# Normalised rows for the residual on ScalarE instead of GpSimd, and the bias sum ahead of the middle norm

## The chip, the cores and the metric

The kernel runs on one core of a Trainium2 chip. The metric is device time of one execution in microseconds (us). Before the change three runs gave 1512.48 us as their median, 1510.82 at the fastest and 1519.61 at the slowest. All data is float32.

The engines are named as the profile names them: PE is TensorE, DVE is VectorE, ACT is ScalarE, POOL is GpSimd, and SP is the engine that issues most DMAs. Each executes its own instructions in order; they meet only at semaphores.

## The reference, cut to what matters

There are 16 sequences ("batches" below) of 512 tokens with 256 channels. The block does, with `ln` a layer norm without weights:

```
a = ln(x)                                  # first norm of the block
n = ln(a) * ln1_w + ln1_b                  # norm of the RWKV layer
a2 = a + time_mix(n) @ w_output            # k, v, r products, WKV recurrence, sigmoid gate
a3 = a2 + channel_mix(ln(a2) * ln2_w + ln2_b)      # a "middle" norm
x = x + a3
x = x + experts(ln(x)) + bias              # only the first 1024 tokens go to experts
x = x + gated_recurrence(ln(x))            # convolution, two gates, linear recurrence
x = x + experts(ln(x)) + bias
```

The routing of the experts covers 1024 tokens, which are batches 0 and 1. For batches 2 to 15 the expert layers leave only the sum of `bias`.

The row `a = ln(x)` is needed in full as the first summand of `a2`. With m the mean and r = 1/sqrt(variance + eps) of a row it is (x - m) * r. The change is about who computes it.

## The kernel before, in words

**Turns.** The work is written out by hand as turns -1 to 16, one function per engine and turn. In turn i batch i goes through its time mix, batch i-1 through its channel mix, and, from turn 4 on, one or more batches through the gated recurrence (index p, in an order of their own). Turns 4 to 8 and 13 to 16 also carry tiles of the experts, marked by the places a, x, b, c, d, e. Turns 9 to 12 have functions of their own: turn 9 merges the output of the first expert layer (`turn_ahead`, on POOL and DVE; ACT and PE use the general turn), turn 10 starts two recurrences (`double_turn`), turn 11 (`turn_behind`) starts the second expert layer, and turn 12 is `turn_after`.

**The path of a batch b.** In turn b-1 DVE takes the statistics of its rows (`stats_in(b)`, L1775 to L1781; it first waits until the kept rows of batch b-1 are there, L1777, as it overwrites their mean). POOL raises the variances to the power -0.5 (`norm1`, L486) and makes the normalised rows `xhat` with four TENSOR_SCALAR instructions (L490). PE transposes them (L1264, `transposes_in`), ACT applies weight and offset (L753), DVE mixes with the shifted rows (L1784, L1791, `mix_first`), and PE makes keys, values and receptances (L1269). ACT takes these out of PSUM: `keys_out` L771, `values_out` L776, `receptances_out` L781. DVE's `weights_of` (L1819 to L1831), ACT's exponentials (L785, L789), DVE's `sums` (L1836 to L1844), ACT's inverse (L793, L795) and DVE's `gated` (L1855, L1857) lead to PE's `outputs` (L1282 on `wo`). DVE's `residual_mid` (L1862) adds the kept rows `y` to it, in place, and takes the statistics of the middle norm. POOL's `norm2` scales them to `xhat`, PE transposes them (`transposes_mid`), and in the next turn the channel mix follows: `channel_key` (L1275), ACT's `relu_of` (L803) and `square_of` (L807), `channel_value` (L1351).

**The kept rows.** `keep1(b)` writes `y` = a on POOL, four TENSOR_SCALAR instructions of 128x256 at L490, and then, for b of 2 and up, adds `bias` to the batch's rows (L511, one TENSOR_TENSOR of 128x1024). It is the last thing that POOL does in turn b-1. `keep2(b)` (L524), behind `norm2(b)`, adds `y` with the time mix in it to the rows.

**POOL's queue** in a general turn i is: next gather of expert rows, `keep3` (a second bias sum, L543), `norm1(i+1)`, gathers, `gated_input` (L550), `scaled_input` (L556), `norm2(i)`, `keep2(i)`, `norm3` of the next recurrence, `mean_power`, `residual` (L566), `keep1(i+1)`. In turn 2 `scatter_tokens` (16 indirect DMAs) stands ahead of `norm2(2)`. Turn 3 begins with `norm_power(0)` (L580), which DVE needs for the experts' rows. Turn 9 begins with `norm1(10)`, then `keep3` and 16 indirect DMAs (`picking`, L600), then `gated_input(5)`, `scaled_input(5)`, `norm2(9)`, and ends with `norm3` of two batches and `keep1(10)`.

**DVE's queue** in turn 9 is: `mix_second(8)`, `stats_in(10)`, `weights_of(9)`, `convolve(5)`, `sums(9)`, `quotient(9)`, `gated(9)`, `scales(5)`, `mix_first(10)`, `residual_mid(9)`, `recur(5)` and on. In most other turns `stats_in(i+1)` comes behind `sums(i)`.

**ACT's queue** at the start of a turn is `keys_out`, `values_out`, a table load, `receptances_out`, then, as far as the turn has them, the second half of an expert tile's GELU (`gelu_of(a, 1)`, L878), `conv_in` (L822, L824), and `relu_of`, `relu_of`, `square_of` of the channel mix. In turn 0 two multiplications of weights follow `receptances_out`, and in turns 11 and 12 a table load and `decays` (L849) do.

Of the kernel before, what the change touches and what calls it, by code (L numbers as in the profile page):

```python
# [119 lines left out]
def hybrid_kernel(nc, x, vecs, bias_row, gamma_row, w_key, w_value, w_recept, w_output, f_w_key, f_w_recept,  # L120
                  f_w_value, w_r_t, w_i_t, w_out_t, expert_weights, expert_indices, w1, w2, out):
    ctx = ExitStack()
    with ctx:
# [88 lines left out]
        gw_whole = space[:, DC * FF:DC * FF + 2 * DC * D].rearrange("p (g c n) -> p g c n", g=2, c=DC)  # L212
        ssq = sb("ssq", [P, TC])
# [74 lines left out]
        ev3 = steps("ev3", numbered("x", DC) + numbered("c", DC), B)  # L288
        keep_y = steps("keep_y", numbered("y", TC), B)
# [170 lines left out]
        def _(pool):  # L460
# [42 lines left out]
            def keep1(b):  # L503
                await_step(pool, zsum, b - 1, "z")
                await_step(pool, plus_z, b - 1, "z")
                await_step(pool, hat2, b - 1, f"h{TC - 1}")
                await_apart(pool, hat1.sem, hat1.count(b, f"h{TC - 1}"))
                scale_rows(y, rows_of(b), 0, 0, keep_y)
                if b >= NB:
                    pool.wait_ge(keep_y.sem, keep_y.count(b, f"y{TC - 1}"))  # L510
                    pool.tensor_tensor(rows_of(b), rows_of(b), wide(bias, TC), ALU.add).then_inc(plus_bias.sem, 1)  # L511
# [97 lines left out]
            def turn(i):  # L609
# [24 lines left out]
                if mixes(i):  # L634
                    norm2(i)
                    keep2(i)
# [6 lines left out]
                if mixes(i + 1):  # L643
                    if i == 1:
                        pool.wait_ge(weights_loaded, 13 * 16)
                    keep1(i + 1)

            def turn_ahead(i, p):
                norm1(i + 1)
                keep3(p)  # L650
                for b in range(NB):
                    picking(0, b)
                gated_input(p)
                scaled_input(p)
                norm2(i)
                keep2(i)
                mean_power(p)
                residual(p)
                norm3(p + 1)
                norm3(p + 2)  # L660
                keep1(i + 1)

            def double_turn(i, p, q):
                norm1(i + 1)
                gated_input(p)
                scaled_input(p)
                norm2(i)
                keep2(i)
                mean_power(p)
                residual(p)  # L670
                keep1(i + 1)

            def turn_behind(i, q, p):
                gated_input(q)
                scaled_input(q)
                norm1(i + 1)
                mean_power(q)
                residual(q)
                norm_power(1)
                norm3(p)  # L680
                keep3(p)
                norm2(i)
                gather(NT)
                keep2(i)
                gather(NT + 1)
                keep1(i + 1)

            def turn_after(i, p, q):
# [7 lines left out]
                next_gather(i, "b")  # L696
                norm2(i)
# [41 lines left out]
        def _(act):  # L739
# [22 lines left out]
            def norm_mid(b):  # L762
                act.wait_ge(tr_mid.sem, tr_mid.count(b, "t"))
                await_step(act, mix1, b + 1, "r1")
                norm_out(xn, "ln2_w", "ln2_b", ev2)

# [123 lines left out]
            def later_turn(i):  # L890
# [13 lines left out]
                if now:  # L904
                    receptances_out(i)
                if a is not None:
# [87 lines left out]
            def early_turn(i):  # L994
# [10 lines left out]
                if now:  # L1005
                    receptances_out(i)
                if i == 0:
# [43 lines left out]
            def double_turn(i, p, q):  # L1051
# [4 lines left out]
                conv_in(p)  # L1056
                relu_of(i - 1, 0)
# [28 lines left out]
            def turn_behind(i, q, p):  # L1086
# [5 lines left out]
                receptances_out(i)  # L1092
                nc.scalar.preload_act_table_set(LOG_EXP)
# [25 lines left out]
            def turn_after(i, p, q):  # L1119
# [6 lines left out]
                receptances_out(i)  # L1126
                nc.scalar.preload_act_table_set(LOG_EXP)
# [1100 lines left out]
```

## Time and profile before

| | |
|---|---|
| median of three runs | 1512.48 us |
| the profiled execution: its own time | 1512.5 us |
| its span, first to last instruction | 1510.5 us |
| mean granted PE clock | 0.936 of full speed |
| PE busy | 1273.7 us, 84% of the span |
| PE weight loads busy | 1020.7 us, 68% |
| DVE busy | 980.1 us, 65% |
| ACT busy | 739.0 us, 49% |
| POOL busy | 682.6 us, 45% |
| DMA, mean | 91 GB/s |

The profiled execution lies at the median; what its time has beyond the span (2.0 us) is the launch and the end of the program. Busy shares are means over turns with different limits, so the sections below read single turns. PE's share counts an instruction from start to its modelled end, at whatever clock was granted.

### The profile page before, as it was taken

To read this page: it belongs to the slowest core of one execution; us is meant where nothing else is said; L and a number is where in the kernel's file an instruction comes from. 1 tells how busy PE (TensorE), PEld (TensorE's weight loads), DVE (VectorE), ACT (ScalarE), POOL (GpSimd) and SP (SyncE) were. 2 spreads that over 40 slices of the span, in tenths; PEclk is the share of its full clock that TensorE was granted. 3 is DMA by queue.
4 is the path that set the end of the run, shared out by engine and by line. 5 is a ranking of instruction groups with operands and counts; after the bars stand their busy time and mean duration, and the time that the engine had idled before them with its cause. 6 is when DMAs were issued, how large, how long until landed. Compare 5 with 4: busy or idle time off the path is not lost. (4 is left out here: it accounts for less than half of the span.)

```text
span 1510.5 us, 16980 instructions
## 1 busy us (share of the span) xinstructions
PE 1273.7 (84%) x6050; PEld 1020.7 (68%) x6050; DVE 980.1 (65%) x1486; ACT 739.0 (49%) x1120; POOL 682.6 (45%) x519
## 2 busy tenths in 40 slices
PE   3398779999999999999987677788989999899871
PEld 1276557777877777788756555576777787788661
DVE  6777773667667576665989787863765557353732
ACT  2363343473645547355645453644463554536550
POOL 5324543436243553633867465644337055143204
PEclk9699989999999999999999899998999999999986
DMA  5000033424334352432111002022434434333143
GB/s 162 14 15 1 14 91 104 161 67 154 116 101 122 106 161 79 150 96 91 53 35 42 1 0 84 8 91 94 153 99 140 137 111 143 126 103 100 63 146 101
DMA packets 98371, 137.27 MB, mean 91 GB/s; under 512 B 9000, under 2 KB 83752, under 8 KB 98280
## 3 DMA queue, kind: packets, MB, share of 16 engines
q1 hardware_dynamic: 87408, 119.93, 24.9%
q0 software_dynamic: 4256, 10.24, 2.5%
q10 hardware_dynamic: 6624, 6.03, 1.2%
q8 instruction: 48, 0.79, 0.2%
q14 instruction: 35, 0.29, 0.1%
HBM read 119.64 MB, written 16.54 MB: 90 GB/s over the span
## 5 line engine op out<-in xcount | busy, mean ns | idle before, releaser
L486 POOL TENSOR_TENSOR rstd<-varis,half_neg 128x4 f32<-128x4 f32 (+1 forms) x48 | 83.7, 1743 | 463.9 <-DVE varis L1780 278.5
L1351 PE MATMUL psum<-fwv,hid 128*128 128x256 f32 x1024 | 243.7, 384 | 12.6 <-ACT hid L807 12.5
L1351 PEld LDWEIGHTS psum<-fwv,hid 128*128 128x128 f32 x1024 | 196.2, 192 | 46.0 <-ACT hid L807 15.8
L1390 PEld LDWEIGHTS psum<-xst,ew 128*128 128x128 f32 x1472 | 180.0, 195 | 33.2 <-ACT xst L872 15.5
L1390 PE MATMUL psum<-xst,ew 128*128 128x128 f32 x1472 | 184.7, 280 | 17.5 <-ACT xst L872 11.0
L1398 PE MATMUL psum<-ew,hidt 128*128 128x256 f32 x736 | 169.6, 384 | 4.9 <-ACT hidt L878 4.9
L1398 PEld LDWEIGHTS psum<-ew,hidt 128*128 128x128 f32 x736 | 140.9, 192 | 30.0 <-ACT hidt L878 6.4
L1264 PE MATMUL psum<-ident,xhat 128*128 128x128 f32 x376 | 55.4, 296 | 90.2 <-POOL xhat L490 82.9
L591 POOL DMA_INDIRECT xs<-xf_rows,token_of_slot x46 | 62.1, 1351 | 121.1 <-PE psum L1378 108.5
L1282 PE MATMUL psum<-wo,dec 128*128 128x256 f32 x256 | 81.7, 489 | 41.7 <-ACT xn L753 23.0
L1264 PEld LDWEIGHTS psum<-ident,xhat 128*128 128x128 f32 x376 | 47.3, 153 | 98.8 <-issue 73.9
L878 ACT ACTIVATE hidt<-psum 128x512 f32<-128x512 f32 x92 | 54.9, 597 | 113.2 <-PE psum L1390 112.8
L803 ACT ACTIVATE hid<-psum 128x512 f32<-128x512 f32 x128 | 75.0, 597 | 63.9 <-PE psum L1275 63.3
L1282 PEld LDWEIGHTS psum<-wo,dec 128*128 128x128 f32 x256 | 63.2, 252 | 58.1 <-ACT xn L753 29.7
L490 POOL TENSOR_SCALAR xhat<-rows_ring,negmean,rstd 128x256 f32<-128x256 f32 x112 | 95.0, 859 | 8.5 <-POOL rstd L486 7.5
L1275 PE MATMUL psum<-xfk_hi,fwk_hi 128*128 128x512 f32 x256 | 95.7, 455 | 0.8 <-issue 0.8
L753 ACT ACTIVATE xn<-psum,vec 128x512 f32<-128x512 f32 x64 | 46.1, 771 | 102.3 <-PE psum L1264 102.3
L1791 DVE SCALAR_TENSOR_TENSOR timely<-dec,vec,xn 128x512 f32<-128x512 f32 x96 | 93.1, 1037 | 0.6
L886 ACT ACTIVATE ys<-psum 128x256 f32<-128x256 f32 x46 | 17.7, 384 | 153.0 <-PE psum L1398 153.0
L1836 DVE TENSOR_TENSOR_SCAN timely<-dec 128x512 f32<-128x512 f32 x32 | 37.4, 1211 | 81.3 <-ACT dec L789 81.3
L1855 DVE SCALAR_TENSOR_TENSOR timely<-timely 128x1024 f32<-128x1024 f32 x16 | 19.7, 1234 | 107.7 <-ACT timely L795 107.7
L1275 PE MATMUL psum<-parts,fwk_hi 128*128 128x512 f32 x256 | 81.2, 398 | 0.0
(220 smaller groups left out, 2795.2 us busy)
## 6 DMA issues: line engine op xcount, KB each, us to landing
ew<-in_w SPq DMA_DIRECT2D x92, 1024.0 KB, 5.0
rows_ring<-in_x SPq DMA_DIRECT2D x14, 512.0 KB, 5.1
out<-rows_ring SPq DMA_DIRECT2D x14, 512.0 KB, 7.7
ys_rows<-ys ACTq DMA_DIRECT2D x46, 128.0 KB
xf_rows<-ew SPq DMA_DIRECT2D x2, 1024.0 KB, 4.4
xf<-in_x SPq DMA_DIRECT2D x2, 512.0 KB, 4.8
space<-in_f_w_key SPq DMA_DIRECT2D x1, 1024.0 KB, 7.9
fwv<-in_f_w_value SPq DMA_DIRECT2D x1, 1024.0 KB, 10.7
```

Of the source, the lines that this page charges most:

```text
L486: pool.tensor_tensor(dst, src, half_neg[:, 0:src.shape[1]], ALU.pow).then_inc(done, 1)
L490: pool.tensor_scalar(dst[:, c, :], src[:, c, :], negmean[n][:, c:c + 1], rstd[n][:, col0 + c:col0 + c + 1], ALU.add, ALU.mult).then_inc(st ...
L591: pool.indirect_dma_start(out=xs[n % 2][:], out_offset=None, in_=xf_rows, in_offset=bass.IndirectOffsetOnAxis(ap=token_of_slot[:, t:t + 1] ...
L803: nc.scalar.activation(hid[:, j % NHID, :], ring[f"f{j}"], ACT.Relu).then_inc(relu.sem, 1)
L878: nc.scalar.activation(hidt[:, 4 * half_no:4 * half_no + 4, :].rearrange("p j n -> p (j n)"), bank_e, ACT.Gelu).then_inc(gelu.sem, 1)
L1264: last = nc.tensor.transpose(bank_t[:, c, k * P:(k + 1) * P], src[:, k, c * P:(c + 1) * P], ident[:])
L1275: last = nc.tensor.matmul(dst, w[a][:, c, m * P:(m + 1) * P], src[b][:, c, :], start=n == 0, stop=n == len(terms) - 1)
L1282: last = nc.tensor.matmul(dst[:, k, :], src[:, c, k * P:(k + 1) * P], w[:, c, :], start=c == 0, stop=c == chunks - 1)
L1351: last = nc.tensor.matmul(rows4[:, k, :], hid[:, j % NHID, k * P:(k + 1) * P], fwv[:, j, :], start=j == 0 and k % 2 == 0, stop=j == FC - 1 ...
L1390: last = nc.tensor.matmul(bank_e[:, j * P:(j + 1) * P], ew1[:, c, at:at + P], xst[:, c, :], start=c == 0, stop=c == DC - 1)
L1398: last = nc.tensor.matmul(bank_e[:, 0:D], hidt[:, j, :], ew2[:, j, :], start=j == 0, stop=j == FC - 1)
L1791: nc.vector.scalar_tensor_tensor(dst[:, c, :], diff[:, c, :], col(m, c), xn[:, c, 0:T], ALU.mult, ALU.add).then_inc(st.sem, 1)
```

## The change

ACT makes the kept rows `y` in place of POOL, as x * r + (-m * r) with a scale and a bias for each row. POOL makes the four products -m * r of a batch (`keep_bias`, 128x4) where `keep1` stood. ACT's new `rows_kept(i)` stands behind `receptances_out(i)` of turn i; in turn 10 it stands behind `conv_in(6)`. POOL's bias sum (L511 before) moves from the end of turn b-1 to turn b, right ahead of `norm2(b)`. The waits on the earlier readers of `y` move to ACT.

```diff
             def keep1(b):
-                await_step(pool, zsum, b - 1, "z")
-                await_step(pool, plus_z, b - 1, "z")
-                await_step(pool, hat2, b - 1, f"h{TC - 1}")
-                await_apart(pool, hat1.sem, hat1.count(b, f"h{TC - 1}"))
-                scale_rows(y, rows_of(b), 0, 0, keep_y)
+                pool.wait_ge(hat1.sem, hat1.count(b, "pow"))
+                pool.tensor_tensor(keep_bias[:], negmean[0][:, 0:TC], rstd[0][:, 0:TC], ALU.mult).then_inc(keep_scales.sem, 1)
+
+            def keep_bias_rows(b):
                 if b >= NB:
+                    if b == NB:
+                        pool.wait_ge(weights_loaded, 13 * 16)
                     pool.wait_ge(keep_y.sem, keep_y.count(b, f"y{TC - 1}"))
                     pool.tensor_tensor(rows_of(b), rows_of(b), wide(bias, TC), ALU.add).then_inc(plus_bias.sem, 1)
...
                 if mixes(i):
+                    keep_bias_rows(i)
                     norm2(i)
                     keep2(i)
...
                 if mixes(i + 1):
-                    if i == 1:
-                        pool.wait_ge(weights_loaded, 13 * 16)
                     keep1(i + 1)
...
+            def rows_kept(b):
+
+                await_step(act, zsum, b - 1, "z")
+                await_step(act, plus_z, b - 1, "z")
+                await_step(act, hat2, b - 1, f"h{TC - 1}")
+                act.wait_ge(keep_scales.sem, keep_scales.count(b, "b"))
+                for c in range(TC):
+                    nc.scalar.activation(y[:, c, :], rows_of(b)[:, c, :], ACT.Identity, bias=keep_bias[:, c:c + 1],
+                                         scale=rstd[0][:, c:c + 1]).then_inc(keep_y.sem, 1)
...
                 if now:
                     receptances_out(i)
+                    rows_kept(i)
                 if a is not None:
                     gelu_of(a, 1)
...
                 receptances_out(i)
                 conv_in(p)
+                rows_kept(i)
                 relu_of(i - 1, 0)
...
                 receptances_out(i)
+                rows_kept(i)
                 nc.scalar.preload_act_table_set(LOG_EXP)
                 decays(q)
...
```

`keep_bias_rows(i)` is put ahead of `norm2(i)` in the functions of turns 9 to 12 as well, and `rows_kept(i)` into each of ACT's turn functions.

## Rows read from the trace of the kernel before

**Rows 1.** Busy time by window: bounds, length, engines (instructions), PE clock, DMA.

```profile
278.00:723.00 445.00, 425.07 (x2161) 349.91 (x2160) 289.68 (x423) 239.77 (x370) 191.18 (x147) 0.98 0.36 115
723.00:779.00 56.00, 50.18 (x207) 38.39 (x206) 51.05 (x68) 34.90 (x47) 48.94 (x35) 0.94 0.20 59
779.00:858.00 79.00, 57.99 (x240) 44.06 (x239) 74.11 (x116) 40.23 (x60) 49.30 (x31) 0.92 0.07 21
```

**Rows 2.** Groups by line and form, POOL: kept rows; busy us, mean ns, idle before.

```profile
L490 POOL TENSOR_SCALAR y<-rows_ring,negmean,rstd 128x256 f32<-128x256 f32 x56 | 77.8, 1402 | 0.5 <-POOL xf L524 0.3 <-POOL rows_ring L524 0.2
```

**Rows 3.** Groups by line and form, ACT: two copies, one with scale and bias columns.

```profile
L824 ACT ACTIVATE space<-psum,vec 128x512 f32<-128x512 f32 x28 | 20.3, 787 | 0.0
L771 ACT ACTIVATE timely<-psum 128x512 f32<-128x512 f32 x32 | 17.8, 596 | 14.0 <-PE psum L1269 8.8 <-ACT ys L886 5.2
L886 ACT ACTIVATE ys<-psum 128x256 f32<-128x256 f32 x46 | 17.7, 384 | 153.0 <-PE psum L1398 153.0
```

**Rows 4.** Timeline of turn 7: start us, us, instruction [idle before <- releaser].

```profile
553.77 0.60 ACT L781 ACTIVATE timely<-psum 128x512 f32<-128x512 f32 x1 [1.12 <-PE psum L1269]
555.55 0.60 ACT L878 ACTIVATE hidt<-psum 128x512 f32<-128x512 f32 x1 [1.19 <-PE psum L1390]
...
608.54 1.89 POOL L486 TENSOR_TENSOR rstd<-varis,half_neg 128x4 f32<-128x4 f32 x1 [5.99 <-DVE varis L1772]
...
618.04 1.04 PE L1264 MATMUL psum<-ident,xhat 128*128 128x128 f32 x8
```

**Rows 5.** Timeline of turn 0, DVE and PE.

```profile
45.76 2.34 DVE L1836 TENSOR_TENSOR_SCAN timely<-dec 128x512 f32<-128x512 f32 x2 [0.18 <-ACT dec L789]
...
60.94 6.45 PE L1282 MATMUL psum<-wo,dec 128*128 128x256 f32 x16 [5.02 <-DVE dec L1857]
```

**Rows 6.** Timeline of turns 2 and 3, DVE, POOL and PE.

```profile
141.77 4.54 DVE L1819 TENSOR_TENSOR_SCAN timely<-decay,timely 128x512 f32<-128x512 f32 x2
...
189.15 1.05 POOL L486 TENSOR_TENSOR rstd<-varis,half_neg 128x4 f32<-128x4 f32 x1
192.74 1.94 PE L1264 MATMUL psum<-ident,xhat 128*128 128x128 f32 x8 [12.21 <-POOL xhat L490]
...
199.86 3.25 DVE L1798 TENSOR_TENSOR parts<-dec,xfk_hi 128x1024 fp32r<-128x1024 f32 x1
...
218.91 0.69 PE L1378 MATMUL psum<-ident,xs 128*128 128x128 f32 x2 [6.11 <-DMA xs<-xf_rows,token_of_slot]
```

**Rows 7.** Timeline of turn 9, DVE, POOL, ACT and PE.

```profile
728.40 1.41 DVE L1765 BATCH_NORM_STATS2 stats<-rows_ring 128x6 f32<-128x256 f32 x4 [0.53 <-POOL y L490]
...
730.95 2.33 DVE L1819 TENSOR_TENSOR_SCAN timely<-decay,timely 128x512 f32<-128x512 f32 x2
...
728.38 2.35 POOL L511 TENSOR_TENSOR rows_ring<-rows_ring,bias 128x1024 f32<-128x1024 f32 x1
...
730.81 0.60 ACT L781 ACTIVATE timely<-psum 128x512 f32<-128x512 f32 x1 [0.93 <-PE psum L1269]
...
774.17 1.89 POOL L486 TENSOR_TENSOR rstd<-varis,half_neg 128x4 f32<-128x4 f32 x1 [1.19 <-DVE varis L1772]
...
778.58 1.06 PE L1264 MATMUL psum<-ident,xhat 128*128 128x128 f32 x8 [1.39 <-POOL xhat L490]
```

**Rows 8.** Timeline of turn 10, POOL, ACT and PE.

```profile
807.22 6.65 POOL L490 TENSOR_SCALAR hidt<-xf,negmean,rstd 128x256 f32<-128x256 f32 x4 [0.20 <-issue]
...
807.43 0.60 ACT L803 ACTIVATE hid<-psum 128x512 f32<-128x512 f32 x1
...
813.46 1.89 PE L1351 MATMUL psum<-fwv,hid 128*128 128x256 f32 x8
...
857.60 1.94 PE L1264 MATMUL psum<-ident,xhat 128*128 128x128 f32 x8 [8.98 <-POOL xhat L490]
```

**Rows 9.** Timeline of turn 12, ACT.

```profile
973.36 1.06 ACT L855 ACTIVATE space<-space 128x1024 f32<-128x1024 f32 x1 [1.59 <-DVE space L1913]
```

**Rows 10.** Busy time by window, just behind a PE wait of 4 us in turn 9.

```profile
761.40:765.00 3.60, 3.59 (x9) 2.88 (x10) 3.53 (x5) 2.98 (x4) 3.27 (x2) 0.50 0.25 73
```

More of the change, by code:

```diff
@@ L212, in hybrid_kernel @@
         gw_whole = space[:, DC * FF:DC * FF + 2 * DC * D].rearrange("p (g c n) -> p g c n", g=2, c=DC)
+        keep_bias = sb("keep_bias", [P, TC])
         ssq = sb("ssq", [P, TC])
@@ L288, in hybrid_kernel @@
         ev3 = steps("ev3", numbered("x", DC) + numbered("c", DC), B)
+        keep_scales = steps("keep_scales", ["b"], B)
         keep_y = steps("keep_y", numbered("y", TC), B)
@@ L654, in turn_ahead @@
                 scaled_input(p)
+                keep_bias_rows(i)
                 norm2(i)
@@ L666, in double_turn @@
                 scaled_input(p)
+                keep_bias_rows(i)
                 norm2(i)
@@ L681, in turn_behind @@
                 keep3(p)
+                keep_bias_rows(i)
                 norm2(i)
@@ L696, in turn_after @@
                 next_gather(i, "b")
+                keep_bias_rows(i)
                 norm2(i)
@@ L1092, in turn_behind @@
                 receptances_out(i)
+                rows_kept(i)
                 nc.scalar.preload_act_table_set(LOG_EXP)
@@ L1126, in turn_after @@
                 receptances_out(i)
+                rows_kept(i)
                 nc.scalar.preload_act_table_set(LOG_EXP)
```

## The prediction

> **What bounds the kernel now.** I first cut the span into windows at the turns. In turns 4 to 8 PE is busy 425.07 of 445 us; in turn 9 it is busy 50.18 of 56, with DVE at 51.05 and POOL at 48.94, and in turn 10 57.99 of 79, with DVE at 74.11 [rows 1]. So the general turns are bound by PE, and turns 9 and 10 by a chain that runs through DVE and POOL. Next I read the groups of POOL and ACT for the price of what moves [rows 2, 3], and then, turn by turn, PE's waits and what each engine did just ahead of them [rows 4 to 9]. In the order of the queues the change touches three places: behind the receptances on ACT, ahead of the middle norm on POOL, and the moment at which DVE may take the next statistics.
>
> **What the parts cost.** POOL's four instructions for the kept rows take 1402 ns each on average, 5.6 us a batch [rows 2]. On ACT a 128x512 instruction with scale and bias columns takes 787 ns; from 512 to 256 columns a copy falls from 596 to 384, so the new ones should take 787 - 212 = 575 ns. Neighbours overlap a little, so I take 2.0 us for the four (bounds 1.8 and 2.3, the sum without overlap) [rows 3]. POOL's new product on 128x4 has no row. Its nearest is the power on 128x4, 1.05 us [rows 6]; a product is simpler, and I take 0.4 (bounds 0.1 and 1.05). The bias sum costs 2.35 us where nothing disturbs it [rows 7].
>
> **General turns (4 to 8, 13 to 15): nothing.** Turn 7 stands for all. ACT ends the receptances at 554.37, is then idle 1.19 us and runs a GELU half, which would come about 0.9 late; the convolution and first relus slide by at most 2.0, and PE has over 3 us of other matmuls queued between each of them and its reader. The bias sum goes into the 5.99 us in which POOL waits for DVE ahead of norm2. There it can also hold DVE up while it mixes, some 2.2 us by the scan below; the middle norm's rows were ready near 613, and PE takes them at 618.04, so 5 us cover that [rows 4]. If that cover were gone, each of these eight turns would cost up to 2.4. What the kept rows leave free at the end of POOL's turn buys nothing, as POOL is idle there soon after. The product of the scales is ready ten microseconds before ACT asks for it.
>
> **Turn 0: +2.0.** DVE's sums waited 0.18 us for ACT's decay exponentials, and PE then waits 5.02 for what comes of them [rows 5]. ACT has no gap from the receptances to there, so the 2.0 go through.
>
> **Turns 2 and 3: +2.35 - 1.0 - 2.1 = -0.75.** In turn 2 POOL comes to norm2 without any idle time, behind 16 scatters, while PE waits 12.21 us [rows 6]: the bias sum adds its 2.35 in full. Leaving its old place helps DVE. Two scans took 4.54 us beside it, against 2.33 undisturbed [rows 6, 7], so DVE gains 2.2. ACT's own 2.0 is late next, so I let 1.0 of it through (bounds 0 and 2.2). In turn 3 the stretched VectorE instruction of 3.25 us, which ran while the bias sum did, gives back about as much, 2.1. It stands ahead of the experts' rows, for whose first gather PE waits 6.11 us [rows 6], so that counts in full (bounds 0 and 2.2).
>
> **Turn 9: +8.8.** Here stats_in(10) is ahead of weights_of(9) in DVE's queue, and it waits for the kept rows of batch 9. Before, POOL had them just in time: DVE waited 0.53 us and began at 728.40 [rows 7]. Now ACT can start them only behind the last receptance, at 731.41, and is done at 733.4. DVE starts its statistics and everything behind them (weights, convolution, sums) 5.1 us later. POOL's norm1(10) needs those statistics, and behind it stand 16 gathers, two products of the recurrence and norm2(9), ahead of which POOL waited only 1.19 us. The bias sum is now in that queue too: 5.1 + 2.35 - 1.19 = 6.3 us at PE, which already waits 1.39 us for these rows [rows 7].
>
> Then there is the lock. Three POOL operations on 128x1024 now stand in a row (L550, L556, the bias sum) while DVE, late as well, mixes six pieces with two inputs each. Each can hold DVE for 2.2 us. Whether DVE is through before they begin turns on about a microsecond; I add 2.5 (bounds 0 and 5). PE waits in new places, ahead of the gate products too, and its clock falls: behind a wait of about 4 us the granted clock was 0.50, against 0.98 over turns 4 to 8 [rows 10, 1]. That is one of the things that would make DVE late enough to collide.
>
> The Trainium skill (SBUF — State Buffer, "Who interferes with whom") says that a VectorE instruction with two SBUF inputs and a GpSimd instruction that reads SBUF exclude each other for a whole instruction. By that rule the trace agrees for the bias sum (2.2 us lost on a scan). Applied to the four kept-row instructions too it would hand DVE up to 2 us a batch back, and turn 11 would come out 2 us shorter, which is that turn's lower bound below.
>
> **Turn 10: +7.9.** The product of the scales of batch 10 stands on POOL behind norm3 of two batches, which ends at 807.22 + 6.65 = 813.87. ACT would be free for rows_kept(10) at 807.43, where its first relu ran before [rows 8]. It now waits until 814.3, works until 816.3, and the relu and square for PE's first channel value come near 818.0. PE stood there at 813.46 without waiting [rows 8]: +4.6. It then runs eight matmuls at half the clock, which took 1.89, so another 1.7. Queued behind the waiting ACT instruction are the relus, the receptance, the exponentials and the gates of the recurrence; all of the turn's later chain hangs on them. Of the 6.3 I let 0.8 vanish in slack between the gates and DVE's mix. At the end of the turn PE waits 8.98 us for the middle norm's rows [rows 8], so DVE's and POOL's chain counts fully, and the bias sum now follows L556 while DVE mixes: +2.35. Together 7.9 (bounds 4.6 and 10).
>
> **Turns 11 and 12: -0.3 and +0.9.** In turn 11 POOL's first product used to start when the bias sum ended; now it starts when ACT is ready, but collides with DVE a few microseconds sooner instead. I take -0.3 (bounds -2 and +2.4). In turn 12 ACT's decays come 2.0 later; ACT was idle 1.59 us behind them, but waiting for DVE's product of these very decays [rows 9]. DVE had about 1.1 to spare: +0.9 (bounds 0.4 and 2.0). The tail, turn 16, has no kept rows.
>
> **Sum.** 2.0 - 0.75 + 8.8 + 7.9 - 0.3 + 0.9 = +18.6 on a span of 1510.5; with the 2.0 around it the time is 1531.1, and I say 1531. The profiled execution, 1512.5, is at the median of the runs shown, so nothing is to be corrected. The low bounds together make +9, 1521.5, the high ones +30, 1543.
>
> **Rivals.** *The waits without the locks.* DVE passes before POOL's three operations in turn 9 and turn 10: 18.6 - 2.5 - 2.35 = +13.8, 1526. For it speaks that in turn 9 six pieces take about 4 us, and POOL arrives about as late as DVE does. Chance 0.22.
>
> *The lock goes against DVE each time.* If POOL's three operations in turn 9 let DVE through one piece at a time, that turn costs 5 instead of 2.5, and turns 10 and 11 reach their upper bounds: 2.5 + 2.1 + 2.7 more, 1538. Chance 0.13. The Trainium skill's rule named above (SBUF — State Buffer) has it that whichever of the two starts first keeps the port; the trace alone has to say which one that is.
>
> *Not slower than before.* The one mechanism: DVE's stretches beside POOL's bias sum were what held the chains, and ACT's new work falls into idle time. The places are turns 2, 3 and 11, with 2.2 each; it decides if the statistics of turn 9 and the product of turn 10 come in time, that is, if ACT waits under a microsecond there. Then the sum is 2.0 + 2.35 - 6.6 = -2.3, 1510. For it: ACT is busy only half the time, POOL loses 84 us of work, and POOL's rows are what PE waits for at 192.74, 778.58 and 857.60 [rows 6 to 8]. Against it: the order of DVE's queue in turn 9 and of POOL's in turn 10. Chance 0.15. To be faster by over 1% it would need 15 us, which no PE wait named here could give without the others moving too.
>
> **Numbers.** About 1% is what a measurement of this kernel can tell from no change: 15.1 us, or above 1527.6 and below 1497.4. The forecast (1531, its own range 1524 to 1536) has 0.45, the rivals 0.22, 0.13 and 0.15, and 0.05 is left for what I don't see. Slower by over 1%: 0.8 of the forecast, all of the second rival, a quarter of the first and some of the rest, 0.57. Faster by over 1%: 0.05. Within 1%: 0.38. The range takes in the locks' upper bound and some of the third rival: 1511 to 1541.
>
> **What would show it.** Right: in turn 9 DVE's statistics wait about 5 us for ACT's kept rows, and PE's transposes of the middle norm wait longer than 1.39; in turn 10 ACT idles some 7 us on POOL's product ahead of rows_kept(10), and PE waits over 4 ahead of a channel value; the turns from 4 to 8 keep their length, 445 us for five; POOL reaches norm2(2) still without idle time. Wrong: four ACT instructions above 2.3 us in sum, or slots of DVE's mix stretched by 2 us in the general turns with PE waiting behind them, or turns 9 and 10 that have not grown.

## The result, and the profile after

The changed kernel takes 1535.16 us (median of four runs, 1530.33 to 1535.99), beside 1511.65 for the kernel before on the same chip: ratio 1.0138, 95% interval 1.0103 to 1.0172. Run again on another occasion (first experiment below) it took 1532.31 (1529.58 to 1533.34), ratio 1.0135, interval 1.0116 to 1.0153. It is slower by over 1%; the forecast was 1531 and slower. The profiled execution took 1530.33 us, with a span of 1527.8; it is the fastest of the first four.

Start with the groups by line and form of the changed kernel: engine, operation, tiles and shape, count, then busy us in sum, mean ns of one, and idle time before them with its releaser.

```profile
L780 ACT ACTIVATE y<-rows_ring,keep_bias,rstd 128x256 f32<-128x256 f32 x56 | 28.9, 590 | 7.2 <-POOL keep_bias L507 7.2
L507 POOL TENSOR_TENSOR keep_bias<-negmean,rstd 128x4 f32<-128x4 f32 x16 | 7.8, 485 | 0.0
L514 POOL TENSOR_TENSOR rows_ring<-rows_ring,bias 128x1024 f32<-128x1024 f32 x14 | 37.9, 2708 | 0.1
L1812 DVE SCALAR_TENSOR_TENSOR timely<-dec,vec,xn 128x512 f32<-128x512 f32 x96 | 114.4, 1259 | 0.6
```

The prices of single instructions came out as taken: ScalarE's kept rows last 590 ns each, four in 2.08 us, and the product of the scales 0.49 on average. All of ScalarE's waiting for the product, 7.2 us, happens once. VectorE's mix on its 96 pieces grew from 93.1 us in the kernel before to 114.4: that is the first sign of where GpSimd's moved sum goes. Most of that growth is in turns where it costs nothing. In each of turns 4 to 8, 13 and 14 the mix of six pieces went from about 6.16 us to about 8.29, and no wait of TensorE stands behind it. The timeline rows of turn 8, first of the kernel before, then of the changed one:

```profile
687.83 6.15 DVE L1791 SCALAR_TENSOR_TENSOR timely<-dec,vec,xn 128x512 f32<-128x512 f32 x6
```

```profile
687.38 8.28 DVE L1812 SCALAR_TENSOR_TENSOR timely<-dec,vec,xn 128x512 f32<-128x512 f32 x6
```

Next, the windows of the changed kernel that hold the same work as those of [rows 1] (busy us of PE, PEld, DVE, ACT and POOL with counts, clock, DMA share, GB/s), and a short one in turn 10. TensorE begins turn 4 and turn 9 some 2 us earlier here than in the kernel before, so the first two windows begin that much earlier:

```profile
275.80:720.90 445.10, 425.29 (x2159) 350.01 (x2158) 294.64 (x423) 248.39 (x390) 166.00 (x132) 0.98 0.36 115
720.90:787.80 66.90, 52.35 (x206) 39.69 (x205) 55.79 (x68) 36.74 (x51) 45.29 (x33) 0.89 0.17 49
787.80:876.60 88.80, 64.21 (x242) 48.69 (x241) 69.81 (x114) 42.02 (x64) 38.84 (x28) 0.83 0.06 18
828.60:833.00 4.40, 4.37 (x10) 3.53 (x11) 2.43 (x12) 4.37 (x6) 1.64 (x1) 0.50 0.27 84
```

The general turns 4 to 8 kept their length (445.1 us for 445.0) and clock. Turn 9 grew from 56.0 to 66.9 us and turn 10 from 79.0 to 88.8. In them the clock fell from 0.94 and 0.92 to 0.89 and 0.83, and GpSimd is busy for less time in stretches that grew: the time is in waits.

Turn 9 in the timeline of the changed kernel (start, duration, instruction, idle before and its releaser), rows that answer to [rows 7]:

```profile
731.37 1.41 DVE L1786 BATCH_NORM_STATS2 stats<-rows_ring 128x6 f32<-128x256 f32 x4 [5.79 <-ACT y L780]
733.86 2.49 POOL L488 TENSOR_TENSOR rstd<-varis,half_neg 128x8 f32<-128x8 f32 x1 [12.20 <-DVE varis L1801]
767.81 10.76 DVE L1812 SCALAR_TENSOR_TENSOR timely<-dec,vec,xn 128x512 f32<-128x512 f32 x6
770.06 2.39 POOL L553 TENSOR_TENSOR space<-space 128x1024 f32<-128x1024 f32 x1
772.60 2.65 POOL L559 TENSOR_TENSOR space<-space 128x1024 f32<-128x1024 f32 x1
775.21 2.80 POOL L514 TENSOR_TENSOR rows_ring<-rows_ring,bias 128x1024 f32<-128x1024 f32 x1
782.02 1.89 POOL L488 TENSOR_TENSOR rstd<-varis,half_neg 128x4 f32<-128x4 f32 x1 [4.00 <-DVE varis L1793]
787.39 1.94 PE L1285 MATMUL psum<-ident,xhat 128*128 128x128 f32 x8 [6.54 <-POOL xhat L492]
```

VectorE waits 5.79 us for ScalarE's kept rows; before, it waited 0.53 for GpSimd's. Then its mix of six pieces takes 10.76 us, under three GpSimd operations on 128x1024. At norm2 GpSimd waits 4.00 us for VectorE instead of 1.19. TensorE's wait for the middle rows grows from 1.39 to 6.54. In the kernel before the mix took 6.53, and one GpSimd product fell into it, 3.6 us behind its start:

```profile
764.19 6.53 DVE L1791 SCALAR_TENSOR_TENSOR timely<-dec,vec,xn 128x512 f32<-128x512 f32 x6
767.78 2.39 POOL L550 TENSOR_TENSOR space<-space 128x1024 f32<-128x1024 f32 x1
```

Turn 10, rows that answer to [rows 8]:

```profile
817.67 6.64 POOL L492 TENSOR_SCALAR hidt<-xf,negmean,rstd 128x256 f32<-128x256 f32 x4 [0.20 <-issue]
824.28 0.63 POOL L507 TENSOR_TENSOR keep_bias<-negmean,rstd 128x4 f32<-128x4 f32 x1
825.02 2.08 ACT L780 ACTIVATE y<-rows_ring,keep_bias,rstd 128x256 f32<-128x256 f32 x4 [7.25 <-POOL keep_bias L507]
828.63 3.78 PE L1372 MATMUL psum<-fwv,hid 128*128 128x256 f32 x8 [4.54 <-ACT hid L823]
857.22 8.34 DVE L1812 SCALAR_TENSOR_TENSOR timely<-dec,vec,xn 128x512 f32<-128x512 f32 x6
869.02 1.86 POOL L488 TENSOR_TENSOR rstd<-varis,half_neg 128x4 f32<-128x4 f32 x1 [5.99 <-DVE varis L1793]
876.18 1.94 PE L1285 MATMUL psum<-ident,xhat 128*128 128x128 f32 x8 [7.46 <-POOL xhat L492]
```

The product of the scales stands behind a norm that lasts 6.64 us; ScalarE waits 7.25 for it, TensorE 4.54 for ScalarE, and its eight matmuls then take 3.78 us instead of 1.89, at a granted clock of 0.50, the lower of its levels, 1.2 GHz (last window above). At the end the mix is stretched as well, from 6.15 to 8.34. In the kernel before it was:

```profile
840.19 6.15 DVE L1791 SCALAR_TENSOR_TENSOR timely<-dec,vec,xn 128x512 f32<-128x512 f32 x6
```

To see what each turn costs, I compare the starts of the same matmuls, transposes of the norms, in two kernels, and take the growth of the difference over each turn. In the kernel before they start at 264.82 us (middle norm of turn 3), 730.61 (the first of turn 9), 778.58, 857.60 and 947.06 (middle norms of turns 9, 10 and 11) and 1003.81 (the second of turn 12). Both profiles of the changed kernel are shown, since one execution can differ from the next:

```
growth against before, us   predicted   first profile   second profile
turns 0 to 3                  +1.25        -2.2             +0.8
turns 4 to 8                   0           +0.1             +0.2
turn 9                        +8.8        +10.9            +10.8
turn 10                       +7.9         +9.8             +9.7
turn 11                       -0.3         -1.4             -1.4
turn 12                       +0.9         +2.3             +2.2
turn 13 to the end             0           -2.1             -2.1
sum                          +18.6        +17.3            +20.2
```

### The profile page after: what moved, and what is told of

Same layout as the page of the kernel before. It is cut to its first block and busy times, and to the rows that moved or that the text cites. A ratio compares the mean times of both kernels' runs of the same rounds, so it can differ in the third digit from the quotient of the medians.

```text
span 1527.8 us, 16995 instructions
## 1 busy us (share of the span) xinstructions
PE 1277.3 (84%) x6050; PEld 1024.2 (67%) x6050; DVE 985.7 (65%) x1486; ACT 767.5 (50%) x1184; POOL 591.9 (39%) x471
## 5 line engine op out<-in xcount | busy, mean ns | idle before, releaser
L1411 PE MATMUL psum<-xst,ew 128*128 128x128 f32 x1472 | 184.2, 279 | 18.3 <-ACT xst L888 10.9
L1812 DVE SCALAR_TENSOR_TENSOR timely<-dec,vec,xn 128x512 f32<-128x512 f32 x96 | 114.4, 1259 | 0.6
L1303 PE MATMUL psum<-wo,dec 128*128 128x256 f32 x256 | 77.8, 471 | 44.0 <-ACT xn L759 27.0
L594 POOL DMA_INDIRECT xs<-xf_rows,token_of_slot x46 | 56.5, 1228 | 130.2 <-PE psum L1399 113.4
L492 POOL TENSOR_SCALAR xhat<-rows_ring,negmean,rstd 128x256 f32<-128x256 f32 x112 | 91.2, 824 | 7.9 <-POOL rstd L488 6.9
```

What stands on the lines that cost most here:

```text
L492: pool.tensor_scalar(dst[:, c, :], src[:, c, :], negmean[n][:, c:c + 1], rstd[n][:, col0 + c:col0 + c + 1], ALU.add, ALU.mult).then_inc(st ...
L594: pool.indirect_dma_start(out=xs[n % 2][:], out_offset=None, in_=xf_rows, in_offset=bass.IndirectOffsetOnAxis(ap=token_of_slot[:, t:t + 1] ...
L1303: last = nc.tensor.matmul(dst[:, k, :], src[:, c, k * P:(k + 1) * P], w[:, c, :], start=c == 0, stop=c == chunks - 1)
L1411: last = nc.tensor.matmul(bank_e[:, j * P:(j + 1) * P], ew1[:, c, at:at + P], xst[:, c, :], start=c == 0, stop=c == DC - 1)
L1812: nc.vector.scalar_tensor_tensor(dst[:, c, :], diff[:, c, :], col(m, c), xn[:, c, 0:T], ALU.mult, ALU.add).then_inc(st.sem, 1)
```

## The experiments

The theory: the loss is waits made by the order of queues, in turn 9 (VectorE's statistics behind ScalarE's kept rows) and in turn 10 (the product of the scales behind GpSimd's norms). The rival: it is locks, GpSimd's bias sum set beside VectorE's mixes. A lock or hold means here that a VectorE instruction takes longer while a GpSimd instruction runs beside it.

**The changed kernel again**, unaltered.

> The changed kernel unaltered, beside the three below on the same chip. Its first four times were 1530.3 (the profiled one) and 1534.8 to 1536.0. Both theories: 1530 to 1536. Its trace is to show whether the stretched mix of turn 9 (10.76 us for six pieces) and ScalarE's wait of 7.25 us in turn 10 come again: if they are what is systematic, within 0.1 us of these.

Measured: 1532.31 us. The mix of turn 9 took 10.75 us and ScalarE's wait in turn 10 came again: both are systematic. Its profiled span is 2.9 us longer than the first one's, and that difference arises in turns 0 and 1. The timeline rows, first of the first profile, then of this one:

```profile
62.87 5.61 PE L1303 MATMUL psum<-wo,dec 128*128 128x256 f32 x16 [6.29 <-DVE dec L1878]
75.60 1.07 PE L1285 MATMUL psum<-ident,xhat 128*128 128x128 f32 x8 [3.68 <-POOL xhat L492]
```

```profile
63.65 6.64 PE L1303 MATMUL psum<-wo,dec 128*128 128x256 f32 x16 [6.28 <-DVE dec L1878]
77.41 1.94 PE L1285 MATMUL psum<-ident,xhat 128*128 128x128 f32 x8 [3.68 <-POOL xhat L492]
```

Behind equal waits the same eight transposes took 1.07 us once and 1.94 once: the granted clock, not the program, made the first profile 3 us shorter there.

**Weights first in turn 9.** One step of VectorE's queue:

```diff
                 mix_second(i - 1)
-                stats_in(i + 1)
                 weights_of(i)
+                stats_in(i + 1)
```

> The changed kernel with one step of VectorE's queue moved in turn 9: the weights of the picked rows of batch 9 stand ahead of the statistics of batch 10, so that only the statistics, not the weights, convolution and sums behind them, stand behind ScalarE's kept rows. Waiting theory: the 5.8 us that VectorE waited there (731.37) fall to about 3, since the weights run in the meantime; the mix of batch 9 begins some 3 us earlier, and the middle rows with it: 3 to 4 us less than the changed kernel (1535 median), about 1531. Lock theory: what made turn 9 long is the mix of six pieces that took 10.76 us beside three GpSimd operations; VectorE comes 3 us earlier and passes ahead of them, the mix falls back to 6.5, and the turn gets 6 to 7 us shorter, about 1528. If neither, GpSimd's own chain (statistics, norm1(10), 16 gathers) holds the turn, and the time stays at 1535.

Measured: 1527.89 us, ratio to before 1.0103 (1.0078 to 1.0129). Turn 9 cost +4.7 instead of +10.9. Timeline:

```profile
765.14 4.06 DVE L1812 SCALAR_TENSOR_TENSOR timely<-dec,vec,xn 128x512 f32<-128x512 f32 x6
770.05 2.39 POOL L553 TENSOR_TENSOR space<-space 128x1024 f32<-128x1024 f32 x1
```

The six pieces take 4.06 us, as GpSimd's first product now starts 4.9 us behind the mix's first piece and no longer 2.25. Turn 9 gained 6.2 us, the size that the lock theory gave. But two things went at once: the mix starts 1.5 us late instead of 5.7 (each counted from the first transposes of the turn, against the kernel before), and its 6.7 us of stretching are gone. Of these 11 us only 6.2 reach TensorE, as GpSimd's queue is last again and comes to norm2 without idle time. The run with the bias sum alone, below, has the stretching without the lateness.

**Scales early in turn 10.** One step of GpSimd's queue, at the end of turn 9:

```diff
+                keep1(i + 1)
                 norm3(p + 1)
                 norm3(p + 2)
-                keep1(i + 1)
```

> The changed kernel with one step of GpSimd's queue moved at the end of turn 9: the 128x4 product of the scales of batch 10 stands ahead of the two output norms instead of behind them. Waiting theory: ScalarE's wait of 7.25 us ahead of the kept rows of batch 10 goes, and TensorE's wait of 4.54 us ahead of the channel value with it; turn 10 loses 5 to 6 of its 8 to 9 us, about 1529. Lock theory: turn 10 is long because its mix takes 8.34 us beside the bias sum (6.15 before) and norm2 stands behind that sum; then the ScalarE wait goes but the transposes of batch 10 come only about 1 to 2 us earlier, about 1533.

Measured: 1525.70 us, ratio 1.0086 (1.0064 to 1.0109). Timeline of turn 10:

```profile
807.61 0.38 POOL L507 TENSOR_TENSOR keep_bias<-negmean,rstd 128x4 f32<-128x4 f32 x1
822.00 2.08 ACT L780 ACTIVATE y<-rows_ring,keep_bias,rstd 128x256 f32<-128x256 f32 x4
829.04 1.89 PE L1372 MATMUL psum<-fwv,hid 128*128 128x256 f32 x8
```

Neither ScalarE nor TensorE waits, and the matmuls are back at 1.89. Turn 10 grew by +4.9 instead of +9.8, as the waiting theory had it: half of that turn's loss was this wait, with the half clock behind it.

**The bias sum behind the middle norm**, in all five turn functions:

```diff
-                keep_bias_rows(i)
                 norm2(i)
+                keep_bias_rows(i)
                 keep2(i)
```

> The changed kernel with the bias sum behind the middle norm in every turn, so that it is never between VectorE's statistics and the rows that TensorE waits for. Lock theory: the two-input VectorE mixes of turns 9 and 10 lose one of the GpSimd operations beside them, and GpSimd 2.35 us in turns 2 and 10: 5 to 7 us less in all, about 1529. Waiting theory: turn 2 gives 2.35 and turn 10 about 2.35, turn 9 at most 1, since VectorE and not GpSimd was last there: 4 to 5 us less, about 1531. If the bias sum costs nothing where it stands: 1535, or more if it now delays the z sum.

Measured: 1524.64 us, ratio 1.0081 (1.0060 to 1.0101), 7.7 to 10.5 under the changed kernel and more than either theory gave. Turn 9's mix takes 8.62 us here and turn 10's 6.25, one GpSimd operation less each. TensorE's wait ahead of the middle norm of turn 2 is 12.21 us, exactly that of before, against 14.48 in the changed kernel. By the comparison of starts turn 9 costs 2.1 less and turn 10 1.3 less. Turn 2 costs 2.3 less up to its middle norm, but turn 3 then gives back 2.0 instead of 3.5 to 3.6, so that some 0.7 are left of it. Another 3.4 arise behind turn 12 (from 1003.81 us of the kernel before on): this run gives 5.5 back there, the changed kernel 2.1. The other runs with the sum behind the norm or left out give back 5.5 to 6.2 there, those with the sum ahead of it at most 2.1. The cause of that stays open.

**The bias sum left out.** The bias is not added to the rows, so ScalarE's half of the change stands alone.

```diff
-                    pool.tensor_tensor(rows_of(b), rows_of(b), wide(bias, TC), ALU.add).then_inc(plus_bias.sem, 1)
+                    pool.engine_nop().then_inc(plus_bias.sem, 1)
```

> The changed kernel with the bias sum left out everywhere (the bias is not added to the rows), its step only counted: what is left is ScalarE's half of the change, with its waits. The changed kernel with the sum behind the norm took 1524.6; if that sum is free there, this takes the same, 1523 to 1526. If it still stretches VectorE's work behind the norm, or GpSimd's z sum, 1518 to 1521. Against the kernel before that leaves some 8 to 13 us as the price of ScalarE's half.

Measured: 1524.84 us, ratio 1.0097 (1.0077 to 1.0118). The four runs fall into two pairs, 1521.2 and 1528.4 to 1528.8, and the median lies between them. So this is the time with the sum behind the norm (1524.64) only within some 4 us; a cost of the sum below that can't be told here. Against before, ScalarE's half is worth +13.5 us by the medians, and 12 to 18 by the interval.

**The bias sum alone.** In the kernel before, only the sum is moved ahead of norm2; GpSimd still makes the kept rows.

```diff
                 scale_rows(y, rows_of(b), 0, 0, keep_y)
+            def keep_bias_rows(b):
                 if b >= NB:
...
+                keep_bias_rows(i)
                 norm2(i)
```

> The kernel before with one half of the change: the bias sum stands ahead of the middle norm, but GpSimd still makes the kept rows. By the steps of the prediction: turn 2 +2.35, turn 3 and turn 2 on VectorE -2.1 and -2.1, turn 9 +1.2 and up to 2.5 of locks, turn 10 +2.35: between 0 and 5 us, about 1515. If the sum's new place is what makes the changed kernel slow (lock theory), it is 10 us or more, 1522 and up; if all comes from ScalarE's kept rows and their waits, it is 1512 within 2 us.

Measured: 1518.17 us, ratio 1.0042 (1.0030 to 1.0054): +6.3, between the theories. Timeline of turn 9:

```profile
725.38 1.40 DVE L1772 BATCH_NORM_STATS2 stats<-rows_ring 128x6 f32<-128x256 f32 x4 [0.53 <-POOL y L490]
727.86 2.48 POOL L486 TENSOR_TENSOR rstd<-varis,half_neg 128x8 f32<-128x8 f32 x1 [2.59 <-DVE varis L1787]
761.16 10.75 DVE L1798 SCALAR_TENSOR_TENSOR timely<-dec,vec,xn 128x512 f32<-128x512 f32 x6
763.42 2.39 POOL L554 TENSOR_TENSOR space<-space 128x1024 f32<-128x1024 f32 x1
```

The statistics are not late (0.53 as before), and the mix still takes 10.75. GpSimd, rid of the sum ahead of its norm1(10), meets the mix 2.26 us behind its start, where it used to be 3.6. Only 0.2 of these 1.3 us are there at norm1(10), as GpSimd waits for VectorE's statistics in both kernels (2.59 us here, 0.39 before); the other 1.1 come in the 16 gathers, which take 23.7 us instead of 24.8, and why they do is not shown. The full collision needs no late VectorE: the sum's new place is enough. By the medians the two halves, +13.5 and +6.3, add up to 19.8 us; the changed kernel lost 20.8 in the first experiment.

**The kernel before with the sum behind the norm.** As above, but with the sum behind norm2.

> The kernel before with the bias sum alone moved, to behind the middle norm; GpSimd still makes all kept rows. Placed ahead of the middle norm it cost 6.3 us (1518.2 against 1511.9). Lock theory: the loss there came from the third GpSimd operation in a row beside VectorE's mix in turns 9 and 10, and from norm2 standing behind it; behind the norm that is gone and VectorE's scans stay undisturbed at the turn's start: 1508 to 1512. Rival: what changed is only that GpSimd comes to norm1(10) and to the gathers of turn 9 2.4 us earlier and its two recurrence products then meet the mix anyway: 1514 to 1517.

Measured: 1514.77 us, ratio 1.0022 (1.0012 to 1.0032). The rival was right. Timeline:

```profile
762.69 8.64 DVE L1798 SCALAR_TENSOR_TENSOR timely<-dec,vec,xn 128x512 f32<-128x512 f32 x6
```

Two holds are left, by the two recurrence products that now come earlier, again 2.26 us behind the mix's start. Turn 9 costs +3.0, where the sum ahead of the norm had +5.2.

**One input instead of two.** The bias sum is replaced by the addition of a constant 0 to the same rows.

```diff
-                    pool.tensor_tensor(rows_of(b), rows_of(b), wide(bias, TC), ALU.add).then_inc(plus_bias.sem, 1)
+                    pool.tensor_scalar(rows_of(b), rows_of(b), 0.0, None, ALU.add).then_inc(plus_bias.sem, 1)
```

> The changed kernel with the bias sum, in its place ahead of the middle norm, replaced by an addition of the constant 0 to the same 128x1024 rows (one input in place of two; the bias is not added). GpSimd stays busy as long or nearly. Theory that only two-input GpSimd operations hold up a two-input VectorE instruction: the mix of turn 9 takes 8.6 us (two holds left) in place of 10.76, that of turn 10 6.2 in place of 8.34, and the time is some 3 to 4 us under the changed kernel, 1528 to 1529. Rival, any GpSimd operation on 1024 columns holds it: 10.8 and 8.3 stay, and the time stays within 2 us of 1532. Rival of the other side: the VectorE instructions slow the one-input operation instead, which then takes over 4 us, and the norm behind it comes later: 1533 to 1537.

Measured: 1528.67 us, ratio 1.0111 (1.0096 to 1.0126), the time that the first theory gave. The profiled execution, though, was the slowest of the four, 1532.43, as long as the changed kernel, so its trace shows the mixes but not the 3.6 us. Timeline of turn 9:

```profile
770.45 9.45 DVE L1812 SCALAR_TENSOR_TENSOR timely<-dec,vec,xn 128x512 f32<-128x512 f32 x6
777.89 3.21 POOL L514 TENSOR_SCALAR rows_ring<-rows_ring 128x1024 f32<-128x1024 f32 x1
```

The mix takes 9.45, between the 10.76 of three two-input operations and the 8.62 of two. So the one-input operation cost VectorE 0.8 us where the two-input one cost 2.1, and itself took 3.21 instead of 2.80. In turn 10 the same: 7.02 with it, against 8.34 and 6.25, and in turns 4 to 8 6.94, against 8.29 and 6.16. All three theories missed the mechanism: it neither holds VectorE fully nor leaves it alone. Turn 8 of this run shows it:

```profile
694.01 3.21 POOL L514 TENSOR_SCALAR rows_ring<-rows_ring 128x1024 f32<-128x1024 f32 x1
694.50 2.84 DVE L1812 SCALAR_TENSOR_TENSOR timely<-dec,vec,xn 128x512 f32<-128x512 f32 x3
```

The last three pieces of the mix run almost wholly inside that one GpSimd instruction. The first of them takes 1.52 us and the other two 0.74 each, about as long as undisturbed.

**All three edits together.** Weights first, scales early, sum behind the norm.

> The changed kernel with all three single edits together: weights ahead of the statistics on VectorE in turn 9, the product of the scales of batch 10 ahead of the output norms on GpSimd, the bias sum behind the middle norm. Theory that there are three separate prices: turn 9 gives 6.5, turn 10 gives 4.9 and about 1.5 of the lock, turn 2 gives 2.2: 1530.3 - 15 = 1515 to 1517. Theory that there is one price, the locks, which each edit happened to dodge: the edits don't add, and it stays at 1523 to 1526, where each of the three came out alone.

Measured: 1510.41 us, ratio 0.9993 (0.9984 to 1.0003). The whole loss is gone, and the time is 5 us below what was expected. Timeline of turn 9:

```profile
764.02 4.07 DVE L1812 SCALAR_TENSOR_TENSOR timely<-dec,vec,xn 128x512 f32<-128x512 f32 x6
768.93 2.39 POOL L553 TENSOR_TENSOR space<-space 128x1024 f32<-128x1024 f32 x1
778.33 1.06 PE L1285 MATMUL psum<-ident,xhat 128*128 128x128 f32 x8 [0.65 <-POOL xhat L492]
```

Turn 9 costs +1.5 and turn 10 +1.1. The transposes run in 1.06 us behind a wait of 0.65, where the changed kernel had 1.94; each single edit still waited 4.0 to 6.6 us there and had 1.94 too. With the short wait the clock stays up, which is part of what the single edits could not give. Turn 12 costs +3.7.

**A hybrid.** GpSimd makes the kept rows of batches 0, 9, 10 and 12, ScalarE the other twelve; the sum stands behind the norm.

```diff
+POOL_KEEPS = (0, 9, 10, 12)
...
             def rows_kept(b):
+                if b in POOL_KEEPS:
+                    return
```

> ScalarE makes the kept rows only where they fall into its idle time: GpSimd makes those of batches 0, 9, 10 and 12 at the end of the turn ahead, as before, ScalarE the other twelve, and the bias sum stands behind the middle norm. If the waits of turns 0, 9, 10 and 12 are all that ScalarE costs and the new place of the sum costs nothing, turns 2 and 3 keep their gain of 2 and the time is at or under the kernel before: 1506 to 1512. If ScalarE's work or the sum's new place also costs in the general turns, 1515 or more.

Measured: 1508.87 us, ratio 0.9988 (0.9978 to 0.9998): ScalarE's half is free where it falls into idle time. GpSimd's first product comes 3.6 us behind the start of turn 9's mix again, and the mix takes 6.51.

**The three edits, and two more.** On top of the three, GpSimd makes the kept rows of batches 0 and 12, and in turn 11 the sum stays ahead of the norm.

> All three edits of the kernel that took 1510.4 together (weights first, scales early, bias sum behind the norm), and two more: GpSimd makes the kept rows of batches 0 and 12, and in turn 11 the bias sum stays ahead of the middle norm. If the waits add up turn by turn, turn 0 gives back 1.5 to 2, and turn 12, which lost 3.7 there, loses 1 to 2: 1506 to 1508. If turn 12's loss comes from its granted clock alone, 1508 to 1510.

Measured: 1508.08 us, ratio 0.9981 (0.9972 to 0.9989), the fastest kernel here: 0.2% under the kernel before. Turn 12 costs +1.1 and by turn 2's transposes 2.8 us are given back against the three edits. It is a rearrangement of the change, not the change as made.

## Why the prediction was right or wrong

The time fell into the range, on the side that had the highest chance, and the two waits named are there. Not every step held, and that the sum comes so close (+17.3 and +20.2 for +18.6) is partly luck: turns 9, 10 and 12 cost some 5.4 us more than predicted, and turns 0 to 3, turn 11 and the end took all of that back in the first profile and most of it in the second.

*Prices of the instructions.* 2.08 us for four kept rows (predicted 2.0), 0.49 for the product (0.4), TensorE's wait of 14.48 for 12.21 where the sum adds in full in turn 2 (2.27 for 2.35): right.

*Turns 0, 2 and 3.* In turn 0 TensorE's wait of 5.02 [rows 5] became 6.29, and with the clock the turn cost 1.1 in one profile and 2.9 in the other, around the 2.0. Turn 1, which had no term, gave another 2.2 back in the first profile and nothing in the second; over 75 to 136 us the granted clock was 0.97 in the one and 0.92 in the other. In turns 2 and 3 the scans went from 4.54 to 2.34 us and the instruction of 3.25 to 1.23, both as predicted; from the transposes at 170.79 us of the kernel before to those at 264.82, turns 2 and 3, the difference shrank by 1.3 in both profiles (predicted 0.75).

*Turns 4 to 8: nothing.* Right: +0.1 and +0.2, 445.1 us for 445.0. The bias sum does hold the mix up by 2.1 us in each of them, as the prediction allowed, and the 5 us of cover swallow it. Within these turns the difference is not steady: up to 677.86 us of the kernel before it grows by 1.8 and 2.0, and from there to 730.61 it falls by 1.6 and 1.9. The rise comes in every rearrangement (1.3 to 2.1), those in which ScalarE makes no kept rows too, and the fall in all but the one with the sum alone behind the norm. Their cause was not isolated.

*Turn 9: +8.8.* It cost +10.9 and +10.8, and of the parts only the first was right. Predicted were 5.1 of late statistics, less 1.19 of slack, 2.35 for the sum on GpSimd's queue and 2.5 for locks. In the following, lateness is counted from the first transposes of the turn, which start 2.1 us earlier than before (728.51 for 730.61). The statistics came 5.1 late (731.37 for 728.40). The mix began 5.7 late. It stands behind VectorE's `gated`, which waits for ScalarE, and ScalarE's queue has the gates of the recurrence ahead of that. TensorE's products for these gates ran at a granted clock of 0.50 behind a new wait of 2.42, four of them in 2.07 us instead of 1.27. The lock took 4.2 (10.76 less 6.53), and GpSimd's four rows behind it 1.0 more (3.13 for 2.17 us). That makes the 10.9. The path was VectorE's all the way, so neither the sum on GpSimd's queue nor the slack was on it: GpSimd waited 4.00 for VectorE at norm2. The step that failed is "I add 2.5": the term was mis-sized, and what happened in this turn is near what the rival had in which VectorE comes through one piece at a time (5 instead of 2.5). The trace before had a row for it that was not read: the mix already took 6.53 there, with one GpSimd product 3.6 us behind its start, where six pieces take 4.07 undisturbed. That GpSimd, rid of the kept rows and the sum at the start of the turn, comes nearer to the mix was not in the working at all; the sum moved alone shows it.

*Turn 10: +7.9.* It cost +9.8 and +9.7. The wait was right to 0.1 (4.54 for 4.6, ScalarE's 7.25 ahead of it), and the half clock too (3.78 less 1.89 is 1.9, for 1.7). The lock cost 2.2 (8.34 less 6.15, for 2.35). Left over are some 2 us: at the first transposes of turn 10 the difference was already 1.6 above that at turn 9's end, since TensorE ran on at the lower clock behind the long wait of 6.54. The granted clock was 0.62 from 787 to 796 us, against 1.00 from 778.5 to 785 in the kernel before, and the sixteen matmuls on `gwo` took 5.16 us instead of 3.72. That carry-over had no term.

*Turn 11: -0.3*, measured -1.4, inside its bounds.

*Turn 12: +0.9*, measured +2.3. ScalarE's and VectorE's part was right: the chain reached TensorE's channel value 1.0 later. Then the clock added 1.3. Timeline, first of the kernel before, then of the changed one:

```profile
981.65 3.49 PE L1351 MATMUL psum<-fwv,hid 128*128 128x256 f32 x8 [4.11 <-ACT hid L807]
984.98 3.62 PE L1282 MATMUL psum<-gwo,space 128*128 128x256 f32 x16
```

```profile
999.78 3.78 PE L1372 MATMUL psum<-fwv,hid 128*128 128x256 f32 x8 [5.00 <-ACT hid L823]
1003.36 4.65 PE L1303 MATMUL psum<-gwo,space 128*128 128x256 f32 x16
```

The sixteen matmuls of the second row went from 3.62 to 4.65; the wait ahead of the first row had been 4.11 and is 5.00. I priced the wait, not the matmuls behind it.

*Turns 13 to the end: nothing.* The difference fell by 2.1 in both profiles. No run isolates why.

*Rivals.* "The waits without the locks" fell: the mixes were caught in both turns. What spoke for it, that six pieces take about 4 us in turn 9, was no reading of that turn, where they took 6.53. "Not slower than before" fell with the changed kernel, but its condition, that the statistics of turn 9 and the product of turn 10 come in time, is what the three edits establish, and they give 1510.4 where it said 1510. That the numbers agree is luck: in these edits the sum stands behind the norm, and they still lose 1.5, 1.1 and 3.7 us in turns 9, 10 and 12 and give 5.7 back behind.

The Trainium skill (SBUF — State Buffer, "Who interferes with whom") has a VectorE instruction with two SBUF inputs contend with a GpSimd instruction that reads SBUF, one of the two being blocked until the other ends. For GpSimd's two-input operations on 128x1024 the trace agrees: with one, two and three of them beside the mix its 4.06 us become 6.5, 8.6 and 10.76. With one input, which reads SBUF all the same, the stretch was 0.8 us, and three pieces ran inside the GpSimd instruction. There the measurement differs from the rule and decides, so the size of the effect has to come from a row of the same kind of operation.

## What to carry to other kernels

Taking work off an engine moves everything behind it forward, into whatever stood there in safety: list the distance between each pair of operations that would collide (here 3.6 us, of which 1.3 were lost) before trusting the gain. An operation handed to another engine brings its inputs' order with it; a 0.4 us product behind a 6.6 us norm cost 5 us. When a wait of several microseconds on TensorE is new or longer, price the matmuls behind it at the lower clock as well.

## What the runs showed of the hardware

Between three GpSimd operations of 2.4 to 2.8 us in a row, VectorE's six two-input pieces got through with 6.7 us of delay in sum, about 2.2 for each operation. A one-input GpSimd operation on the same 128x1024 delayed them by 0.8 us and itself took 3.21 us instead of the 2.80 of the two-input one. So the engines do not meet at semaphores alone. The eight 128x128 transposes take 1.06 us at full clock and 1.94 at half, and which one comes can differ between two executions of one kernel (rows of the second profile above). GpSimd's tiny product on 128x4 lasted from 0.19 to 1.19 us over its 16 runs; what sets its duration is not shown.
